# Causal attention and the GELU mixture as one pipelined loop, with the causal mask added by TensorE

### What does this kernel compute?

```python
def _layernorm(x, axis=-1, eps=1e-05):
    m = jnp.mean(x, axis=axis, keepdims=True)
    v = jnp.var(x, axis=axis, keepdims=True)
    return (x - m) / jnp.sqrt(v + eps)
...
    def _L2_attn_ref(x, wq, bq, wk, bk, wv, bv, wo, bo):   # H = 64
        q = x @ wq + bq
        k = x @ wk + bk
        v = x @ wv + bv
        scale = 1.0 / math.sqrt(H)
        w = jnp.einsum('bqh,bkh->bqk', q, k) * scale
        seq = x.shape[1]
        mask = jnp.triu(jnp.ones((1, seq, seq), dtype=w.dtype), 1) * -100000000000.0
        w = w + mask
        w = jax.nn.softmax(w, axis=-1)
        z = jnp.einsum('bqk,bkh->bqh', w, v)
        z = z @ wo + bo
        return z

    def _L2_ffn_ref(x, Wg, bg, W1, b1, W2, b2):            # E = 8
        xf = x.reshape(-1, Hd)
        logits = xf @ Wg + bg
        gates = jax.nn.softmax(logits, axis=-1)
        idx = jnp.argmax(gates, axis=-1)
        h = jax.nn.gelu(jnp.einsum('th,ehi->tei', xf, W1) + b1, approximate=False)
        y = jnp.einsum('tei,eih->teh', h, W2) + b2
        out = jnp.take_along_axis(y, idx[:, None, None], axis=1)[:, 0, :]
        return out.reshape(B, S, Hd)
...
    x = x + _L2_attn_ref(_layernorm(x, axis=-1), ...)
    x = x + _L2_ffn_ref(_layernorm(x, axis=-1), ...)
```

### Which lines change?

The stages of layer 2 become one function with one loop over steps. In step s TensorE works on the experts' products of block s, on the weighting, projection, second transposition and logits of block s+1, and on the first transposition, queries, keys, values and scores of block s+2, in an order written out below; steps run from -2 to 8. Queries and keys come from one product with 128 output rows, and the keys are moved to rows 0 to 63 by a DMA. The scale is folded into the queries. The weighting multiplies the transposed probabilities as moving data, up to 512 columns each, and the result needs no transposition before the projection; the division by the row sums follows the projection, and the value bias goes through the output weights once, ahead of the loop. The mask is a product of the identity with the mask tile, accumulated onto the scores; the row maximum is negated by the reduction itself. The experts' products have two PSUM banks in place of four for the hidden units and one in place of two for the output. ScalarE now has GELU, square root and exponential in each step.

```diff
-def normalise(nc, net, tag, src=None, g=None, b=None):
...
-def skewed(eng, *stages):
...
-def measure(nc, net, tag):
...
-def causal_attention(nc, net, d):
...
-def top1_gelu_products(nc, net, d, oh, E):
...
-def moe_top1_gelu(nc, net, d):
...
+def causal_and_gelu(nc, net, d):
+
+    a = lambda n: d[f"L2_attn_{n}"]
+    H, E, BIG = a("wq").shape[1], 8, 1e30
+    scale = H ** -0.5
+    SPLACE = ((1, 0), (2, 0), (1, P), (0, 0))
+    PROB = (0, P, 3 * P, 6 * P)
+    TPLACE = ((0, 0), (1, 0), (2, 0), (1, 3 * P))
+    ORDER = (1, 0, 2, 3)
...
+        sps = [p.ps(f"sps{i}") for i in range(3)]
+        tps, ups, yps = p.ps("tps"), p.ps("ups"), p.ps("yps", [P, TC, D])
+        hps = [p.ps(f"hps{i}") for i in range(2)]
+
...
+        steps = range(-2, B + 1)
...
+            for c in range(B):
+                sp.wait_ge(qk_done, c + 1)
+                wait_for(sp, s_ready, c - 2, TC)
+                sp.dma_start(kT[c % 2][:, :], qk[c % 2][H:2 * H, :]).then_inc(k_moved, 16)
...
+            pool.wait_ge(bc_done, 1)
+            for c in range(B):
+                pool.wait_ge(xn1_done, c + 1)
+                xt = net.x[:, tiles(c), :]
+                nc.gpsimd.tensor_tensor(xt, xt, over_tiles(bc[:, :], TC), ALU.add).then_inc(x_biased, 1)
...
+            def turn_first(c):
+                pe.wait_ge(xn1_done, c + 1)
+                wait_for(pe, xT_done, c - 2)
+                for k in range(TC):
+                    last = nc.tensor.transpose(tps[:, tok(k)], xn1[c % 2][:, k, :], net.ident[:, :])
+                last.then_inc(x1_turned, 1)
+
+            def queries_and_keys(c):
                 pe.wait_ge(xc_done, c + 1)
+                nc.tensor.matmul(tps[:, :], wqk[:, :], xc[c % 2][:, :], start=True, stop=True).then_inc(qk_ready, 1)
+
+            def values(c):
+                wait_for(pe, o_added, c - 1)
+                for k in range(TC):
+                    last = nc.tensor.matmul(ups[:, H * k:H * (k + 1)], xc[c % 2][:, tok(k)], wv[:, :], start=True, stop=True)
                 last.then_inc(v_ready, 1)
 
+            def scores(c):
+                pe.wait_ge(qk_done, c + 1)
+                pe.wait_ge(k_moved, 16 * (c + 1))
+                wait_for(pe, PT_done, c - 1)
+                for q in ORDER:
+                    bank, off = SPLACE[q]
                     n = (q + 1) * P
+                    nc.tensor.matmul(sps[bank][:, off:off + n], qk[c % 2][0:H, q * P:n], kT[c % 2][:, 0:n],
+                                     start=True, stop=False)
+                    nc.tensor.matmul(sps[bank][:, off + q * P:off + n], net.ident[:, :], mask[:, :],
+                                     start=False, stop=True).then_inc(s_ready, 1)
+
+            def turn_prob(c):
+                pe.wait_ge(p_done, c + 1)
+                for k in range(TC):
+                    bank, off = TPLACE[k]
+                    for q in range(k, TC):
+                        last = nc.tensor.transpose(sps[bank][:, off + (q - k) * P:off + (q - k + 1) * P],
+                                                   prob[c % 2][:, PROB[q] + k * P:PROB[q] + (k + 1) * P], net.ident[:, :])
+                last.then_inc(p_turned, 1)
+
+            def weigh(c):
+                pe.wait_ge(PT_done, c + 1)
+                pe.wait_ge(v_done, c + 1)
+                wait_for(pe, ohT_done, c - 1)
+                for k in range(TC):
+                    last = nc.tensor.matmul(ups[0:H, k * P:S], V[c % 2][:, k, :], PT[k][c % 2][:, :],
+                                            start=(k == 0), stop=(k == TC - 1))
+                last.then_inc(z_ready, 1)
+
+            def project(c):
                 pe.wait_ge(z_done, c + 1)
+                for k in range(TC):
+                    last = nc.tensor.matmul(ups[:, tok(k)], zT[c % 2][:, tok(k)], wo[:, :], start=True, stop=True)
+                last.then_inc(o_ready, 1)
+
+            def turn_second(c):
+                pe.wait_ge(xn2_done, c + 1)
+                wait_for(pe, qk_done, c + 1)
+                for k in range(TC):
+                    last = nc.tensor.transpose(tps[:, tok(k)], xn2[c % 2][:, k, :], net.ident[:, :])
+                last.then_inc(x2_turned, 1)
+
+            def logits(c):
+                pe.wait_ge(xT_done, c + 1)
+                wait_for(pe, v_done, c + 1)
+                for k in range(TC):
+                    last = nc.tensor.matmul(ups[:, E * k:E * (k + 1)], xT[c % 2][:, tok(k)], wg[:, :], start=True, stop=True)
+                last.then_inc(lg_ready, 1)
+
             def turn_choice(c):
+                pe.wait_ge(oh_done, c + 1)
+                for k in range(TC):
+                    last = nc.tensor.transpose(ups[0:E, tok(k)], oh[c % 2][:, k, :], net.ident[:, :])
+                last.then_inc(oh_turned, 1)
+
+            def up(c, e):
                 u = E * c + e
+                if u >= 2:
+                    pe.wait_ge(h_done, u - 1)
                 if e == 0:
+                    pe.wait_ge(off_done, c + 1)
+                nc.tensor.matmul(hps[u % 2][:, :], only[:, e, :], off[c % 2][:, :], start=True, stop=False)
+                nc.tensor.matmul(hps[u % 2][:, :], W1[:, e, :], xT[c % 2][:, :], start=False, stop=True).then_inc(up_done, 1)
 
             def down(c, k):
                 if k == 0:
                     pe.wait_ge(h_done, E * (c + 1))
+                    pe.wait_ge(ohT_done, c + 1)
+                    wait_for(pe, y_added, c - 1)
+                nc.tensor.matmul(yps[:, k, :], ohT[c % 2][:, tok(k)], b2[:, :], start=True, stop=False)
                 for e in range(E):
+                    last = nc.tensor.matmul(yps[:, k, :], h[c % 2][:, e, tok(k)], W2[:, e, :], start=False, stop=(e == E - 1))
                 if k == TC - 1:
                     last.then_inc(y_done, 1)
 
...
+            for s in steps:
+                if here(s + 1):
+                    weigh(s + 1)
+                if here(s):
+                    if s == 0:
+                        pe.wait_ge(only_ready, 1)
+                        pe.wait_ge(e_loaded, 64)
+                    up(s, 0)
+                    up(s, 1)
+                if here(s + 1):
+                    project(s + 1)
+                if here(s + 2):
+                    turn_first(s + 2)
+                if here(s):
+                    up(s, 2)
+                    up(s, 3)
+                if here(s + 2):
+                    if s + 2 == 0:
+                        pe.wait_ge(qk_loaded, 64)
+                        pe.wait_ge(v_loaded, 16)
+                    queries_and_keys(s + 2)
+                    values(s + 2)
+                if here(s):
+                    up(s, 4)
+                    up(s, 5)
+                    up(s, 6)
+                if here(s + 2):
+                    scores(s + 2)
+                if here(s):
+                    up(s, 7)
+                    down(s, 0)
+                if here(s + 1):
+                    turn_second(s + 1)
+                if here(s):
+                    down(s, 1)
+                if here(s + 1):
+                    if s + 1 == 0:
+                        pe.wait_ge(g_loaded, 32)
+                    logits(s + 1)
+                if here(s):
+                    down(s, 2)
+                if here(s + 2):
+                    turn_prob(s + 2)
+                if here(s + 1):
+                    turn_choice(s + 1)
+                if here(s):
+                    down(s, 3)
 
...
+        def _(act):
...
+            for s in steps:
+                if here(s + 1):
+                    copy_weighed(s + 1)
+                if here(s):
+                    if s == 0:
+                        act.wait_ge(e_loaded, 64)
+                    gelu(s, 0)
+                    gelu(s, 1)
+                if here(s + 2):
+                    copy_first(s + 2)
+                if here(s):
+                    gelu(s, 2)
+                    gelu(s, 3)
+                if here(s + 2):
+                    copy_queries_and_keys(s + 2)
+                    copy_values(s + 2)
+                if here(s):
+                    for e in range(4, E):
+                        gelu(s, e)
+                if here(s + 1):
+                    root(s + 1)
+                if here(s + 2):
+                    exponentials(s + 2)
+                if here(s + 1):
+                    copy_choice(s + 1)
...
+        def _(v):
...
+            def maxima(c):
+                wait_for(v, p_done, c - 2)
+                for i, q in enumerate(ORDER):
+                    bank, off = SPLACE[q]
+
+                    v.wait_ge(s_ready, TC * c + (1, 3, 3, 4)[i])
+                    last = nc.vector.tensor_reduce(nb[c % 2][:, q:q + 1], sps[bank][:, off:off + (q + 1) * P], AX.X, ALU.max,
+                                                   negate=True)
+                last.then_inc(nb_done, 1)
+
+            def add_attention(c):
+                v.wait_ge(o_ready, c + 1)
+                v.wait_ge(p_done, c + 1)
+                v.wait_ge(x_biased, c + 1)
```

(184 more changed lines are left out.)

308 lines of the change are left out of this document (96 added, 212 removed).

### What did one profiled run look like?

How to read it: one execution, slowest core, us unless ns; L and a number is a source line. 1 busy time by engine, 2 the same in 40 slices (tenths; PEclk the granted TensorE clock), 3 DMA queues, 4 the chain that set the end, 5 groups by cost and what they waited for, 6 DMA issues and landing times. The chain is left out here.

```text
span 1741.9 us, 22681 instructions
## 1 busy us (share of the span) xinstructions
PE 1396.7 (80%) x6994; PEld 787.8 (45%) x6994; DVE 986.0 (57%) x2717; ACT 788.3 (45%) x1600; POOL 504.4 (29%) x675
## 2 busy tenths in 40 slices
PE   5899999999952398357998895788589995999587
PEld 1233333333222297123655564355436664777432
DVE  7778888888446565389778533343520014555345
ACT  2567777777730154465664422322043322455344
POOL 4344244432100342855534432100000001321056
PEclk6899999999975599567999897776589996999889
DMA  5111111111052022102243240000000000000001
GB/s 149 41 49 48 43 38 50 53 47 29 11 161 45 20 60 46 33 14 50 51 84 64 50 98 5 0 1 0 1 25 1 1 1 18 1 1 1 2 30 31
DMA packets 75336, 63.24 MB, mean 36 GB/s; under 512 B 19131, under 2 KB 63372, under 8 KB 75220
## 3 DMA queue, kind: packets, MB, share of 16 engines
q1 hardware_dynamic: 71887, 56.13, 13.2%
q0 software_dynamic: 2304, 4.72, 1.1%
q10 hardware_dynamic: 1028, 0.98, 0.2%
HBM read 47.57 MB, written 13.79 MB: 35 GB/s over the span
## 5 line engine op out<-in xcount | busy, mean ns | idle before, releaser
L1060 DVE TENSOR_REDUCE a_nm<-a_aps 128x1 f32<-128x512 f32 x512 | 333.7, 687 | 74.7 <-PE a_aps L825 74.7
L1024 ACT ACTIVATE a_prob<-a_sps 128x512 f32<-128x512 f32 x512 | 271.5, 597 | 114.1 <-PE a_sps L837 113.2
L825 PE MATMUL a_aps<-a_K,a_Q 96*128 96x512 bf16 x512 | 195.6, 402 | 12.6 <-DMA a_K<-k_parts 12.3
L837 PE MATMUL a_sps<-a_Q,a_K 99*128 99x512 bf16 x512 | 156.6, 385 | 1.2 <-ACT a_prob L1024 1.2
L1529 POOL TENSOR_TENSOR p_h<-p_sl,p_t 128x512 f32<-128x512 f32 x72 | 106.5, 1498 | 143.9 <-issue 53.4
L846 PE MATMUL a_ops<-a_prob,a_Vg 128*32 128x512 f32 x1024 | 136.2, 606 | 0.0
L825 PEld LDWEIGHTS a_aps<-a_K,a_Q 96*128 96x128 bf16 x512 | 50.4, 98 | 139.9 <-DVE a_nm L1060 91.3
L1669 ACT ACTIVATE p_sl<-p_up_a 128x512 f32<-128x512 f32 x72 | 42.9, 597 | 110.8 <-PE p_up_b L1559 110.8
L2268 DVE TENSOR_TENSOR x_resid<-x_resid,m2e_yps 128x512 f32<-128x512 f32 x8 | 5.5, 688 | 148.2 <-PE m2e_yps L2218 148.2
L2259 ACT ACTIVATE m2e_h<-m2e_hps,m2e_b 128x512 f32<-128x512 f32 x64 | 43.1, 683 | 96.1 <-PE m2e_hps L2207 95.5
L1559 PE MATMUL p_up_b<-x_normT,p1w_w 128*128 128x512 f32 x144 | 75.9, 609 | 6.7 <-DVE p_t L1777 6.7
(11 more groups left out here) (515 smaller groups left out, 2780.4 us busy)
## 6 DMA issues: line engine op xcount, KB each, us to landing
p_G<-gates_by_expert SPq DMA_DIRECT2D x32, 512.0 KB
a_Q<-q_parts SPq DMA_DIRECT2D x192, 32.0 KB
a_K<-k_parts SPq DMA_DIRECT2D x31, 96.0 KB
q_parts<-a_partsq SPq DMA_DIRECT2D x7, 384.0 KB, 2.8
k_parts<-a_partsk SPq DMA_DIRECT2D x7, 384.0 KB, 2.8
token_outputs<-m0e_y SPq DMA_DIRECT2D x40, 64.0 KB, 1.5
m0w_w<-in_L_ffn_W SPq DMA_DIRECT2D x1, 2048.0 KB, 9.3
m0w_w<-in_L_ffn_W SPq DMA_DIRECT2D x4, 512.0 KB, 10.1
```

The costliest lines, as they stand in the source:

```text
L825: nc.tensor.matmul(aps[n % 3][:, :], Q[0:MAX, head, q * P:(q + 1) * P], K[0:MAX, head, :], start=True, stop=True).then_inc(a_ready, 1)
L837: nc.tensor.matmul(sps[(NS * u + k) % 3][:, :], K[0:KB, head, k % TC * P:(k % TC + 1) * P], Q[0:KB, head, :], start=True, stop=True).then_ ...
L1024: nc.scalar.activation(prob[u % 2][:, k // TC, k % TC, :], sps[n % 3][:, :], ACT.Exp).then_inc(p_done, 1)
L1060: nc.vector.tensor_reduce(nm[u % 2][:, s:s + 1], aps[n % 3][:, :], AX.X, ALU.max, negate=True).then_inc(a_used, 1)
```

### What were the times without the change?

| | us |
|---|---|
| time, median of 3 runs | 1733.59 |
| lowest and highest of them | 1729.91, 1737.28 |
| the profiled execution: its time | 1743.69 |
| the profiled execution: its span | 1741.9 |
| PE busy in the span | 1396.7 (80%) |
| PEld busy | 787.8 (45%) |
| DVE busy | 986.0 (57%) |
| ACT busy | 788.3 (45%) |
| POOL busy | 504.4 (29%) |
| mean granted TensorE clock, share of full | 0.856 |

### What did the forecast say?

TensorE was taken to bound layer 2: 236 us for eight blocks, 24 for waits, about 20 for the first two steps and about 4 for the end make 284 of 382.7 us, so 1637 us, range 1608 to 1672.

### Faster or slower?

The kernel now needs 3.1% less time.

| | before | after |
|---|---|---|
| time, us, median of 4 runs each | 1735.43 | 1680.27 |
| lowest and highest | 1729.91, 1739.53 | 1678.87, 1685.06 |
| layer 2 in the profiled execution, us | 382.7 | 328.3 |
| span of the profiled execution | 1741.9 | 1677.1 |

The ratio is 0.9689, with a 95% interval of 0.9654 to 0.9724: the kernel is 3.1% faster. The profiled spans differ by 64.8 us, more than the medians do: the profiled execution before took 1743.69 us, 8.3 us above its median, and 10.6 us of the difference lies ahead of layer 2, where nothing changed. Layer 2 itself gave 54.4 us, which is the gain of the medians. The forecast was 98.

A forecast was written before the change was run, and what follows sets the result against it.

The forecast's parts named there:

- The step that said so: Layer 2's attention and routing lose time to TensorE waits and low clock; work placed between experts' products can shrink both.
- 29.5 us a block and 236 us for eight: Joined loop of layer 2: TensorE's work at full clock, experts' products 17.8 us plus attention and routing 11.7 us per block.
- 17.8 us a block: Experts' products in layer 2: TensorE time per block, taken as (1446.0 - 1321.6)/7 from the earlier trace.
- Scores and mask were put at 3.3 us: Attention in the joined loop: scores at 2.3 us and the mask product at 1.0 us of TensorE per block.
- the 3 us a step for waits: Joined loop: waits left by the order, behind the last GELU and the square root, 24 us in all.
- about 20 us over their work: First two steps of the joined loop: a latency chain with little to overlap, costing about 20 us beyond their work.
- the waits keep the clock at attention's 0.68 throughout: Rival for the whole joined loop: 236/0.68 + 48 = 395 us, kernel 1746 us; called unlikely, no chance of its own.
- the forecast 284: All of layer 2 after the change: 284 us in place of 382.7 us, about 98 us less.
- 1.0 us a block of TensorE: Mask product in layer 2's attention: only 1.0 us of TensorE per block, taking four small additions a block off VectorE.

### Why was the prediction wrong: the mechanism held, TensorE's work was sized too small?

The forecast was 1637 us and 98 us of gain; the kernel took 1680.27 us, 3.1% less than before (ratio 0.9689, interval 0.9654 to 0.9724), a gain of 55 us. (The sum's 98 us, taken off the 1733.59 us then known, give 1636, not 1637; the difference does not matter.)

**What the gain comes from.** The step that said so was right: attention and routing lost time to TensorE's waits and to a low granted clock, and the experts' products fill both. Attention before ran at a clock of 0.68; the steady part of the joined loop runs at 0.98 with TensorE busy 230.38 of 240.3 us. With the same instructions in the same loop, but each step's experts' products taken after all of its attention work, the kernel took 1765.97 us in its one run, 86 us above the changed kernel and 29 us above the kernel before, which took 1736.75 us beside these runs. Its steady step took 48.8 us in place of 35.2: TensorE was idle 7.3 us of it in place of 1.3, and the clock was 0.81 in place of 1.00. So the interleaving is the cause of the gain; the smaller number of stages, barriers and instructions does not give it without that. What those save by themselves was not measured.

**The step that failed: "29.5 us a block and 236 us for eight".** The prediction added up TensorE's work on one block, experts' products and attention, to 29.5 us. A steady step took 35.2 us, of which only 1.3 us are waits, so a block's work is 33.9 us. Three terms made the difference of 4.4 us, about 36 us for eight blocks, and the waits gave some back.

- The experts' products were put at 17.8 us a block, from the first and the last addition to the residual, divided by seven. The last of these intervals is short, 1446.03 - 1436.45 = 9.6 us, since no next block's first products stand in it; from the first to the second addition it is 1340.85 - 1321.6 = 19.2 us. That is 1.4 us a block, 11 us in all, misread in the trace of before.
- The same products grew by 1.8 us a block, about 15 us. Before, four small bf16 products with 8 rows of weights came in a row and then the float32 products with 128 rows, 1.15 us an expert; in the joined loop they alternate, 1.38 us. With the bf16 product padded to 128 rows by zeros, a pair took 1.07 us and the kernel 1662.50 us, 17.8 us less than the changed kernel.
- Scores and mask were put at 3.3 us and took 4.61, about 10 us in all, because products with 64 rows alternate with mask products of 128 rows. With the scores padded to 128 rows by zeros they took 3.15 us and the kernel 1661.59 us, 18.7 us less than the changed kernel. The sum had charged columns only, and no change of shape.
- Against these, the 3 us a step for waits were too much, as the trace shows 1.3: 13 us back. The order does leave the two waits that the prediction named, behind the last GELU (0.78 us) and behind the second normalisation (0.55 us).

The Trainium skill states, in "TensorEngine Tiling (Array Packing)", section Key Properties, that "Changing tiling mode (not just tile) drains the TensorE". The traces here agree with that as far as they go: 0.31 us a pair at full clock goes away when both products have 128 rows. That a product with 8 or 64 rows counts as a mode of its own is a reading; the runs show only the price of changing the number of rows.

**The second term that failed: "about 20 us over their work" for the filling steps.** The prediction put the first two steps, which only fill the loop, at their work plus 20 us for a chain of waits. They took 61.2 us. Their TensorE work at full clock, with the durations of the steady step, is about 21 us (an estimate from those rows), so the excess is about 40 us. The chain itself was sized well: TensorE was idle 20.8 us. But the prediction took the work at full clock, while the granted clock there was 0.54 and TensorE was busy 40.40 us. From its start to the start of the mask product behind it, the 512-column score product took 1078.87 - 1076.86 = 2.01 us in the first step and 1.06 us in a steady one. These two lines are of the filling step's timeline of the kernel after:

```profile
1076.86 2.07 PE L1973 MATMUL c_sps<-c_kT,c_qk 64*128 64x512 f32 x2
...
1078.87 0.79 PE L1975 MATMUL c_sps<-c_mask,ident 128*128 128x128 f32 x2
```

The prediction had kept a low clock only as a rival for the whole loop ("the waits keep the clock at attention's 0.68 throughout", 1746 us). That did not happen in the steady steps, but it did in these two. Together the misread period, the dearer pairs, the scores with mask, the waits and the filling steps make 11 + 15 + 10 - 13 + 20 = 43 us of the 44 by which the layer's 328.3 us missed the forecast 284.

**The mask.** The prediction called the mask product 1.0 us a block of TensorE and counted four additions off VectorE as a plus. It cost 2.25 us a block: scores alone take 2.36 us in place of 4.61 with the mask. In the step TensorE is the limit and VectorE is busy a third of the time (78.66 us of 240.3), so the trade goes the wrong way: the joined loop with the mask added by VectorE took 1657.94 us, 22 us less than with the mask on TensorE, and 79 us less than the kernel before. In the profiled executions 15.6 us of that lie in the steady stretch and 9.5 in the two filling steps. But most of the price is the change of rows and not the mask's columns: with the mask on TensorE and the scores padded to 128 rows the kernel took 1661.59 us, only 3.7 us more than with the mask on VectorE, and the ranges of the two overlap (1659.40 to 1665.27, and 1655.33 to 1660.34).

**What stays open.** Without the mask products, and with the scores padded, the filling steps ran at a higher clock, 0.60 and 0.68 in place of 0.54, and were almost 10 us shorter. Where their products were the same as in the changed kernel, they were the same too: 61.8 us at 0.54 with the bf16 product padded, which they do not hold, and 61.0 us at 0.54 with the experts' products taken last. What lets the clock rise sooner in them was not tried. Nor was a kernel with several of these edits at once.

### What carries over to other kernels?

Where a loop is made of products that wait on other engines, put dense products from another stage between them, piece by piece; it is the placing within the step that pays, since the same products in one lump cost 86 us here. Once TensorE is the limit, leave to an idle engine what it can do (here worth 22 us, of which under 4, no more than the spread of the runs, are left once the rows are equal), and give neighbouring products the same number of rows, by zero rows if need be. When such a step is sized from a trace, take a block's period from its middle, charge each change of shape, and price the filling steps at the clock that a waiting stage has, not at the full one.

### What did the runs show of the hardware?

- A change in the weights' number of rows between products costs time that no row of the profile names. At full clock a float32 product of 128 columns took 0.22 us from start to start between products of 128 rows, and 0.42 us when its neighbours had 64 rows; a bf16 and float32 pair of 512 columns took 1.07 us with 128 rows each and 1.38 us with 8 and 128. What the rows show is when the next weight load starts: with scores of 64 rows the load for the last mask product started at 1210.73 us, as the score product before it ran out (1209.68 + 1.12), and its own product at 1210.74; with scores of 128 rows a mask product's load started at 1228.46, 0.21 us ahead of its product at 1228.67. Zero rows add nothing: the bf16 product of 512 columns is listed with 0.38 us at 8 rows and at 128.
- The change of number type had no such price: the pair with 128 rows each took 1.07 us, against four bf16 products in 0.96 us and eight float32 ones in 3.63 us before, which make 1.15 us a pair. There the number of rows changes twice for four pairs, and the four took 4.59 - 4 x 1.07 = 0.31 us more than padded pairs do; where they alternate, each pair takes 0.31 us more.
- The two filling steps ran at a clock of 0.54 in three kernels that had the same products in them (61.2, 61.8 and 61.0 us), at 0.68 with the scores padded to 128 rows (51.4 us), and at 0.60 without the mask products (51.7 us). In the padded kernel the 512-column score product of the first step already took 0.86 us to the next start (1077.80 - 1076.94), as in its steady step; in the changed kernel it took 2.01 us. These are single traces, and why the clock rose there is not shown.
